# Forty of the 98 edge groups summed by products from cells of (source bin, 16 supertiles); the flag taken from running counts; the program unrolled

### Which function is being tuned?

```
h   = relu(layernorm(x))
msg = relu(h[dst] + edge_attr)                       # per edge
h   = (1 + eps) * h + segment_sum(msg, src)          # sum by src: unsorted
x   = x + relu(layernorm(h @ W1 + b1) * gamma + beta) @ W2 + b2
h2  = relu(layernorm(x))
agg = segment_sum(edge_weight * h2[src], dst)        # rows by src, sum by dst
x   = x + where(deg > 0, agg, h2)
```

### Which lines change?

The groups 24 to 63 (supertiles 96 to 255) form ten cells of 16 supertiles. For these the first layer's slots are laid out as (source bin, cell), 128 slots each, and each message row carries its source lane, its dst and its weight; when the slots are read back, these three columns are kept on chip. In the second layer the rows of those 160 supertiles are not fetched. For each of the 980 blocks (98 source bins in each of ten cells), two to a turn, 490 turns, TensorE spreads the lanes (a 256-column product), VectorE makes a one-hot of them, TensorE expands the block's h2 rows from the h2 tile of the bin, which is on chip, ScalarE evicts them, VectorE makes a weighted one-hot over 544 nodes, and TensorE sums the block into two PSUM banks of 272 columns; after 98 blocks VectorE adds them to aggT. The other 231 supertiles are fetched as before, spaced over the same turns; the degree windows are made for all 391, now with a 98-row product. The histogram goes; the greatest and least running count at the end of each segment of groups, and the reach of the windows, are checked while the first layer runs, and the flag is read after it. b2 is added by VectorE in the first layer rather than by GpSimd ahead of it. deg stays on chip, and the rows of nodes without edges come in by a second product at the end. The fast programs are unrolled.

```diff
...
+    cells_from, cells_to = 24, 64
+    segments = ([Segment(0, 24, 0, 1, 0, 0, 640, 384)]
+                + [Segment(24 + 4 * u, 28 + 4 * u, 1, 6, u, 1, P, 32) for u in range(6)]
+                + [Segment(48 + 4 * u, 52 + 4 * u, 2, 4, u, 1, P, 32) for u in range(4)]
+                + [Segment(64, 73, 3, 1, 0, 2, 2 * P, 112), Segment(73, ROWS, 4, 1, 0, 0, 640, 384)])
+    stores = [Store(5, 384, 24, 1), Store(6, 32 * 6, 4, 6), Store(4, 32 * 4, 4, 4), Store(2, 112, 9, 1),
+              Store(5, 384, ROWS - 73, 1)]
...
+        fetched = list(range(0, CELL_FROM)) + list(range(CELL_TO, supers))
+        GS = len(fetched)
+        DS = CELL_TO - CELL_FROM
+
+        def sum_turn(g):
+
+            return int((g + 2.0) * PAIRS / GS)
+
+        def weigh_turn(g):
+            return int((g + 1.5) * PAIRS / GS)
+
+        windows_seq = sorted([(sum_turn(g), 0, g) for g in range(GS)]
+                             + [(int((d + 0.5) * PAIRS / DS), 1, d) for d in range(DS)])
+        items = [(turn, fetched[n] if not only else CELL_FROM + n, None if only else n)
+                 for turn, only, n in windows_seq]
+        item_of = {g: it for it, (turn, i, g) in enumerate(items) if g is not None}
+        cell_turn = [(NJ * (s + 1) - 1) // 2 for s in range(CELLS)]
...
+            def fast_gathers():
+                for g, i in enumerate(fetched):
+                    c, n = g % SUPERS, width(i)
+                    pool.wait_ge(gather_idx_ready, g + 1)
+                    if g >= SUPERS:
+                        pool.wait_ge(agg_done, item_of[g - SUPERS] + 1)
+                    pool.sem_inc(pool_turns, 1)
+                    for t in range(TILES):
+                        nc.gpsimd.indirect_dma_start(
+                            gathered[0:n, c, t, :], None, h2_dram,
+                            bass.IndirectOffsetOnAxis(gather_idx[0:n, c, t:t + 1], 0)).then_inc(gathered_landed[c], 16)
...
+                def spread_lanes(m):
+                    h, r = divmod(m, P)
+                    size = min(P, PAIRS - P * h)
+                    pe.wait_ge(lane_rows_ready, h + 1)
+                    if m >= 2:
+                        pe.wait_ge(lane_hot_ready, m - 1)
+                    nc.tensor.matmul(lane_ps[m % 2][:, 0:2 * P], ident_b[0:size, r:r + 1].to_broadcast([size, P]),
+                                     lane_rows[h // 2][0:size, h % 2, :], start=True, stop=True).then_inc(lanes_spread, 1)
+
+                def expand(m):
+                    pe.wait_ge(lane_hot_ready, m + 1)
+                    if m >= 2:
+                        pe.wait_ge(cell_rows_ready, m - 1)
+                    for t in range(2):
+                        j = (2 * m + t) % NJ
+                        if 2 * m + t < NJ and j % CHUNK == 0:
+                            whole_h2(j // CHUNK)
+                        mm = nc.tensor.matmul(rows_ps[m % 2][:, t * D:(t + 1) * D], lane_hotT[:, m % 2, t, :],
+                                              h2_in[:, j * D:(j + 1) * D], start=True, stop=True)
+                    mm.then_inc(expanded, 1)
+
+                def sum_blocks(m):
+                    pe.wait_ge(cell_rows_ready, m + 1)
+                    for t in range(2):
+                        n = 2 * m + t
+                        s, j = divmod(n, NJ)
+                        pe.wait_ge(node_hot_ready, n + 1)
+                        if j == 0 and s:
+                            pe.wait_ge(sums_added, adds["cell", s - 1])
+                        for half in range(2):
+                            mm = nc.tensor.matmul(cell_ps[half][:, 0:HALF], cell_rows[:, m % 2, t, :],
+                                                  node_hot[n % 3][:, half * HALF:(half + 1) * HALF],
+                                                  start=j == 0, stop=j == NJ - 1)
+                        mm.then_inc(block_summed, 1)
+
+                def sum_window(it):
+                    turn, i, g = items[it]
+                    n, b = width(i), it % 2
+                    pe.wait_ge(onehot_ready, it + 1)
+                    if it >= 2:
+                        pe.wait_ge(sums_added, adds["item", it - 2])
+                    if g is not None:
+                        pe.wait_ge(weighted, TILES * (g + 1))
+                        for t in range(TILES):
+                            nc.tensor.matmul(agg_ps[b], gathered[0:n, g % SUPERS, t, :], onehot[0:n, b, t, :],
+                                             start=t == 0, stop=t == TILES - 1)
+                    for t in range(TILES):
+                        mm = nc.tensor.matmul(deg_ps[b], ones[0:n, 0:NJ], onehot[0:n, b, t, :],
+                                              start=t == 0, stop=t == TILES - 1)
+                    mm.then_inc(agg_done, 1)
...
+                for turn in range(LAST_TURN):
+                    if turn + 2 < PAIRS:
+                        spread_lanes(turn + 2)
+                    if turn + 1 < PAIRS:
+                        expand(turn + 1)
+                    if turn < PAIRS:
+                        sum_blocks(turn)
+                    while it < len(items) and items[it][0] == turn:
+                        sum_window(it)
+                        it += 1
...
+                def evict(m):
+                    act.wait_ge(expanded, m + 1)
+                    if m >= 2:
+                        act.wait_ge(block_summed, 2 * (m - 1))
+                    nc.scalar.copy(cell_rows[:, m % 2, :, :], rows_ps[m % 2][:, 0:2 * D].rearrange(
+                        "p (t d) -> p t d", t=2)).then_inc(cell_rows_ready, 1)
...
+                def hot_lanes(m):
+                    dve.wait_ge(lanes_spread, m + 1)
+                    if m >= 2:
+                        dve.wait_ge(expanded, m - 1)
+                    nc.vector.tensor_scalar(lane_hotT[:, m % 2, :, :].rearrange("p t e -> p (t e)"),
+                                            lane_ps[m % 2][:, 0:2 * P], node_col[:, 0:1], None,
+                                            ALU.is_equal).then_inc(lane_hot_ready, 1)
+
+                def hot_nodes(n):
+                    if n >= 3:
+                        dve.wait_ge(block_summed, n - 2)
+                    nc.vector.tensor_scalar(node_hot[n % 3], iota[:, :], cell_dst[:, n:n + 1], cell_w[:, n:n + 1],
+                                            ALU.is_equal, ALU.mult).then_inc(node_hot_ready, 1)
+
...
+                def add_item(it):
+                    turn, i, g = items[it]
+                    k, c = divmod(i, SUPERS)
+                    lo = dve.value_load(bases_lo[k:k + 1, c:c + 1], min_val=0, max_val=P - 1)
+                    hi = dve.value_load(bases_hi[k:k + 1, c:c + 1], min_val=0, max_val=NJ - 1)
+                    dve.wait_ge(agg_done, it + 1)
+                    if g is not None:
+                        base = dve.value_load(bases_i[k:k + 1, c:c + 1], min_val=0, max_val=N - 1)
+                        at = bass.ds(base, WIN)
+                        added()
+                        nc.vector.tensor_tensor(aggT[:, at], aggT[:, at], agg_ps[it % 2], ALU.add).then_inc(sums_added, 1)
+                    added()
+                    add_deg(it % 2, bass.ds(lo, WIN), bass.ds(hi, 1))
+
+                def add_cell(s):
+                    k, c = divmod(CELL_FROM + s * CELL_SUPERS, SUPERS)
+                    dve.wait_ge(block_summed, NJ * (s + 1))
+                    base = dve.value_load(bases_i[k:k + 1, c:c + 1], min_val=0, max_val=aggT_words - SPAN)
+                    for half in range(2):
+                        at = bass.ds(base + half * HALF, HALF)
+                        added()
+                        nc.vector.tensor_tensor(aggT[:, at], aggT[:, at], cell_ps[half][:, 0:HALF], ALU.add).then_inc(
+                            sums_added, 1)
...
+                for turn in range(LAST_TURN + 1):
+                    if turn + 2 < PAIRS:
+                        hot_lanes(turn + 2)
+                    for n in range(2 * turn + 3, 2 * turn + 5):
+                        if n < NBLOCKS:
+                            hot_nodes(n)
+                    while summed_up < len(items) and items[summed_up][0] == turn - 1:
+                        add_item(summed_up)
+                        summed_up += 1
+                    for s in range(CELLS):
+                        if cell_turn[s] == turn:
+                            add_cell(s)
+                    while hot < len(items) and items[hot][0] <= turn + 1:
+                        window_hot2(hot)
+                        hot += 1
...
-                for hot, of, count in ((hot_hi, bin_hi, A_BINS), (hot_lo, bin_lo, B_BINS)):
-                    for a in range(count):
-                        nc.vector.tensor_scalar(hot[m % 2][:, 0:w // 8, a * 8:(a + 1) * 8],
-                                                of[:, c0:c1].rearrange("p (g u) -> p g u", u=8), float(a), None,
-                                                ALU.is_equal).then_inc(hot_ready, 1)
...
+            def add_b2(n):
```

(186 more changed lines are left out.)

1474 lines of the change are left out of this document (722 added, 752 removed).

### What did one profiled run look like?

One profiled execution on the slowest core, in us unless ns is written; L12 is line 12 of the kernel. 1 busy time (PEld: TensorE's weight loads), 2 busy tenths in 40 slices (PEclk: granted clock), 3 DMA queues, 4 the chain that ended last, 5 costly groups with the idle time before them and its releaser, 6 DMA issues.

```text
span 4441.0 us, 73083 instructions
## 1 busy us (share of the span) xinstructions
PE 3111.2 (70%) x17368; PEld 2636.7 (59%) x17368; DVE 1965.1 (44%) x7634; ACT 1074.7 (24%) x3674; POOL 3152.2 (71%) x3293
## 2 busy tenths in 40 slices
PE   1877778778889988889797555555555555555555
PEld 1655557667777767777697455545554555445544
DVE  7555557777676767777686111111111111111114
ACT  4111111111111111111255222222222222222221
POOL 3577777777777777777433777777777777777774
PEclk7555557886766676776898555555555555555555
DMA  8777445555555555555454421221221212122122
GB/s 238 220 228 227 148 139 178 174 176 174 171 172 178 178 167 173 177 178 174 138 161 126 105 53 53 53 53 53 53 53 53 53 53 53 53 53 53 52 53 82
DMA packets 317711, 546.66 MB, mean 123 GB/s; under 512 B 72186, under 2 KB 160644, under 8 KB 310871
## 3 DMA queue, kind: packets, MB, share of 16 engines
q0 software_dynamic: 100096, 208.20, 15.6%
q10 hardware_dynamic: 49648, 153.98, 13.3%
q1 hardware_dynamic: 167885, 183.50, 13.0%
HBM read 365.86 MB, written 179.54 MB: 123 GB/s over the span
## 4 chain that ended last, share of the span: by engine, by line
POOL 20%; issue 15%; DMA 11%; PE 11%; ACT 3%; ACTq 1%; DVE 1%; POOLq 0%; DVEq 0%; SPq 0%
POOL gathered L784 17%; DMA gathered<-h_scratch,gather_idx 7%; PE psum L1060 4%; DMA slots_scratch<-arena 4%; POOL slots_scratch L720 3%; PE psum L998 3%; ACT gathered L1307 2%; PE psum L1008 1%; PE psum L1027 1%; ACTq L1172 1%; DVE X L1793 1%; PE psum L1063 1%; PE psum L1000 0%; PE psum L1017 0%; DVE X L1780 0%
## 5 line engine op out<-in xcount | busy, mean ns | idle before, releaser
L720 POOL DMA_INDIRECT slots_scratch<-arena x1564 | 1540.6, 985 | 531.0 <-issue 509.9
L784 POOL DMA_INDIRECT gathered<-h_scratch,gather_idx x1564 | 1476.6, 944 | 491.7 <-issue 468.9
L1060 PE MATMUL psum<-onehot,gathered 128*128 128x64 f32 x3128 | 767.9, 427 | 833.1 <-ACT gathered L1307 833.1
L1060 PEld LDWEIGHTS psum<-onehot,gathered 128*128 128x128 f32 x3128 | 696.3, 328 | 943.8 <-issue 909.3
L1737 DVE TENSOR_TENSOR acc<-acc,psum 128x64 f32 x391 | 86.7, 222 | 1627.5 <-PE psum L1063 1627.5
L857 PE MATMUL psum<-arena 64*128 64x128 f32 x3128 | 651.8, 370 | 2.3 <-DMA arena<-h_scratch 2.3
L1149 ACT ACTIVATE arena<-arena 128x512 f32<-128x512 f32 x391 | 246.2, 630 | 1673.4 <-DMA slots_scratch<-arena 1653.8
L857 PEld LDWEIGHTS psum<-arena 64*128 64x128 f32 x3128 | 552.2, 263 | 47.0 <-issue 2.5
L889 PEld LDWEIGHTS psum<-arena 128*128 128x128 f32 x2940 | 557.5, 273 | 20.9 <-DVE arena L1506 3.6
L889 PE MATMUL psum<-arena 128*128 128x128 f32 x2940 | 555.5, 359 | 3.0 <-DVE acc L1523 3.0
L1307 ACT ACTIVATE gathered<-gathered,w_col 128x128 f32<-128x128 f32 x1564 | 499.2, 389 | 15.3 <-DMA gathered<-h_scratch,gather_idx 15.3
(11 more groups left out here) (139 smaller groups left out, 2554.7 us busy)
## 6 DMA issues: line engine op xcount, KB each, us to landing
arena<-in_edge_attr SPq DMA_DIRECT2D x390, 256.0 KB
arena<-slots_scratch ACTq DMA_DIRECT2D x294, 330.0 KB
slots_scratch<-arena ACTq DMA_DIRECT2D x48, 792.0 KB, 5.2
arena<-slots_scratch SPq DMA_DIRECT2D x98, 330.0 KB, 3.0
slots_scratch<-arena POOLq DMA_INDIRECT x1564
gathered<-h_scratch,gather_idx POOLq DMA_INDIRECT x1564
slots_scratch<-arena ACTq DMA_DIRECT2D x1, 12672.0 KB, 61.4
arena<-h_scratch SPq DMA_DIRECT2D x392, 32.0 KB
```

The source lines that it names most:

```text
L720: nc.gpsimd.indirect_dma_start(slots_dram[m], bass.IndirectOffsetOnAxis(slot_idx[0:n, c, t:t + 1], 0), msg[0:n, c, t, :], None).then_inc(s ...
L784: nc.gpsimd.indirect_dma_start(gathered[0:n, c, t, :], None, h2_dram, bass.IndirectOffsetOnAxis(gather_idx[0:n, c, t:t + 1], 0)).then_inc( ...
L1060: nc.tensor.matmul(agg_ps[b][:, 0:WIN], gathered[0:n, c, t, :], onehot[0:n, b, t, :], start=t == 0, stop=t == TILES - 1)
```

### How long did it take before?

| | us |
|---|---|
| time, median of 3 (4439.14 to 4443.47) | 4441.22 |
| the profiled execution's own time | 4442.8 |
| its span | 4441.0 |
| TensorE busy | 3111.2 (70%) |
| VectorE busy | 1965.1 (44%) |
| ScalarE busy | 1074.7 (24%) |
| GpSimd busy | 3152.2 (71%) |
| GpSimd scatters of the first layer, x1564 | 1540.6, and 531.0 idle before them |
| GpSimd gathers of the second layer, x1564 | 1476.6, and 491.7 idle before them |

### Did it help?

Run time went up by 5.0%.

The changed kernel takes 4661.28 us (median of 4, 4656.65 to 4668.44) against 4441.91 us before: a ratio of 1.0496, 95% interval 1.0478 to 1.0514. It is slower by 219 us, where 3850 us was forecast. The span of the profiled execution is 4666.7 us (its time 4668.44).

The account below looks back on a forecast made before the run. Both layers were taken as bound by GpSimd's indirect DMAs, with VectorE setting the second layer's turn after the change. 4441 less 540 (second layer) and 40 (earlier scatters) gave 3860, rounded to 3850 us, range 3670 to 4080.

Parts of the forecast that it names:

- the turn would move off GpSimd: Second layer: 924 gathers left, 1153 us or 2.35 us per turn, so TensorE or VectorE sets the turn.
- A granted clock between the two levels: Second layer: TensorE some 70% busy at full clock, so its clock was expected between half and full.
- register loads and waits, an estimate, 0.4 to 0.5: Second layer, VectorE: estimated us per turn for register loads and waits, one term of its 2.85 us.
- VectorE's sum: Second layer, per turn: one-hots 1.4, lanes 0.37, windows and additions about 0.6, loads and waits 0.4 to 0.5: 2.85 us.
- the longer of the two engines' sums: Second layer: VectorE's 2.85 us per turn, against TensorE's 2.0 at full clock, was taken to set the turn.
- 0.123 us each: TensorE's price per product at full clock, from 1623 node-stage products in 200 us; used for the second layer's turn.
- the forecast 2.85: Second layer: us per turn, set by VectorE; 490 turns make 1397 us, against 1952 before, 540 saved.
- The first layer keeps its 1564 scatters and their pace: First layer: scatter count and speed unchanged, so only their earlier start saves time, 40 us.
- The earlier start: First layer: without the histogram the first scatter starts at about 100 us instead of about 142, 40 saved.
- The way to the slower side that had been named: Second layer: half clock, TensorE's 4.1 us serial plus 0.3 waits, 4.4 per turn, about 4600 us; slower had chance 0.07.

### Why was the prediction wrong?

**Main cause.** The changed kernel is slower than the one before (4661.28 us against 4441.91) because VectorE's register loads stand in its in-order stream between the last node one-hot of a turn and the window one-hot that TensorE waits for. With the same loads moved ahead of the turn's one-hots, and nothing else changed, the kernel took 4200.25 us in place of 4661.28, 0.946 of the kernel before; with the loads replaced by constants, 4199.29. With the loads left in their place and only the addresses of the window and degree additions made constant it still took 4568.55.

**That the turn would move off GpSimd was right.** 924 gathers are left and GpSimd waits more than it works in the second layer (1125.5 us idle, 851.6 busy in one stretch of 2000 us). A granted clock between the two levels was right too (0.94).

**The step that failed first: "register loads and waits, an estimate, 0.4 to 0.5" us in a turn on VectorE.** No row of the kernel before carried it: its one load per supertile lay hidden, since its VectorE waited for TensorE most of the second layer (1627.5 us ahead of its 391 window additions). After, VectorE stands idle 1.5 us ahead of a fetched window's addition (three loads, 234.9 us over 153) and 1.2 us ahead of a degree-only one (75.7 over 64), together 0.96 us a turn (325 turns in these 1400 us). The Trainium skill's page "DMA: Bandwidth & Descriptors", in "Latency and other measured facts", gives about 600 ns as the floor of a `tensor_load`, without saying what is loaded from where. The trace differs if a load of a register is meant: the load itself took 0.31 us (306 ns, the median of 258), and 0.6 us is what lies between the starts of two loads in a row (3499.41 and 3500.05 us), with a register operation of 0.19 us in it. The size alone was not the trouble. The estimate was added to VectorE's sum, and the longer of the two engines' sums was taken for the turn, as if the other engine ran on meanwhile. TensorE cannot: node one-hots are made only when earlier blocks are summed, the loads come behind them, and the window one-hot behind the loads. TensorE then waited, and its clock did not stay up: 86% busy at 0.94 in 2600 to 4000 us, against 99% at 1.00 with the loads moved. The turn took 4.31 us in place of 3.39, 490 x 0.92 = 451 us of the 461 that moving the loads gave back.

**The step that failed second: "0.123 us each" for a product at full clock.** This was read from the node stage of the kernel before. The 1623 products in 200 us of the node stage were 1623 instructions, and an f32 product is two of them: 3128 rows for 391 x 4 products were in the profile before. A block's two 272-wide products are four instructions, and a turn's eight take 1.83 us, not 1.05. The Trainium skill's page "FP8 and Floating Point Precision", in "TensorE Precision Notes", says that a true f32 product goes four times through the array; by the trace, a 256-wide bf16 product takes 0.11 us of the chain and an f32 one of 272 columns 0.46, which agrees (3.9 times as long per column). So TensorE needs 3.35 us a turn at full clock (with the loads moved, 1384.61 us busy in 413 turns), not 2.0, and it, not VectorE, is the limit once the loads are out of the way: a turn of 3.39 us in place of the forecast 2.85 is 490 x 0.54 = 265 us more. That this work alone made the kernel slow fell by trial: with one product of each block left out the kernel still took 4538.55 us; only without the loads did that product count, 4199 down to 3823.

**The step that failed third: "The first layer keeps its 1564 scatters and their pace".** The earlier start came as forecast (102.1 us against 141.6). But the scatters took 1.047 us in the mean from 800 to 2000 us, against 0.983 before, and the last began at 2201.8 us where about 2118 was forecast: 84 us. A scatter was longer when it began while one of two one-hots ran on VectorE, the one of the lanes of the read-back slots or the one of the messages' bins; those that began during neither took 0.967 us. Both one-hots were in the kernel before, but after the change the scatters began earlier in the first and more often in the second: over the first layer, those that began during the lane one-hot took 48 us more in all than as many of the others, against 25 before, and those that began during the bin one-hot 54, against 18. The rest, some 14 us, is that the other scatters took 0.967 us in place of 0.958. With the lane one-hot cut to one block of 128 columns the mean was 0.990, the last scatter began at 2129.8, and the kernel took 4592.69 us, 69 us less; the bin one-hot was not changed in any run, and its share is read from the traces. The Trainium skill's page "GPSIMD Engine Reference", in "Specifications", names such contention, with VectorE instructions that have two SBUF inputs. The trace agrees: both one-hots have two, and the 207 scatters that began during an addition of 0.68 us with one input in PSUM (L1629) took 0.967 us. What moved the starts of the scatters against VectorE's work stays open.

**The sum.** The forecast added up to 3860 us, rounded to 3850; the measured time is 801 us above the sum. A turn of 4.31 us in place of 2.85 is 490 x 1.46 = 715 us (451 for the place of the loads and 265 for TensorE's price), and the scatters 84: 799 us. That it meets to 2 us is partly luck, since the turn was read in one stretch of the second layer. The way to the slower side that had been named, a turn of 4.4 us, came close in length (4.31) but not in kind: it was to come from a clock that stays at half, and the clock was 0.94.

### What carries over to other kernels?

A register load on an engine whose next result another engine waits for can cost its whole length: here VectorE stood 0.96 us a turn at the loads, and moving them took 0.92 us off the turn. Put it at the head of the stretch in which the engine waits anyway, and look for idle time marked as issue ahead of additions with addresses from registers. Price f32 products by the product and not by the row: count the rows of a known loop first. When a cost is added to an engine's sum, check by the order of its stream whether the others can run on while it lasts.

### What was not expected of the hardware?

The gain from moving the loads (461 us) was nearly twice the wait that the trace put on the window one-hot (TensorE waited 227.6 us for it in 2000 us, 490 turns of which take 4.31 us each: about 240 us in all). TensorE's time shows the rest. From 2600 to 4000 us it was idle 0.62 us a turn for all its waits, against 0.04 with the loads moved, and busy 3.69 us a turn against 3.35: over 490 turns 284 us of idle time and 166 of longer work, 450 in all. The longer work goes with the clock, which was 0.94 with the gaps and 1.00 without; that the clock is all of it is not shown. And an indirect DMA's time on GpSimd depended on what VectorE ran as it started: 0.967 us in the mean for most scatters, 1.40 for those that began with 0.2 us or more of the lane one-hot left, and 1.23 for those that began during the bin one-hot.
